# Warming products, casts, first queries and a norm put in another order at the head of a decoder kernel

## The chip, the cores and the metric

The kernel runs on all 8 cores of one Trainium2 chip (two dies of four cores). Each core computes two of the 16 sequences, with the same program and no exchange between cores. The metric is the device time of the slowest core in microseconds (us), the median of several runs. A profile is one execution, shown for its slowest core unless another is named.

## The reference

The input x has 16 sequences of 256 tokens with 128 features; a context has 64 tokens with 64 features for each sequence. Three blocks, each on a normalized x and added to it:

```
def _layernorm(x): return (x - mean(x)) / sqrt(var(x) + 1e-5)      # over the 128 features
x = x + attn(_layernorm(x))            # 16 heads of 8, banned: j > i; q = x Wq^T, k = x Wk^T, v = x Wv^T; then Wo
x = x + xattn(_layernorm(x), ctx)      # causal self attention with biases, plus cross attention to ctx; then Wp, bp
x = x + layers(_layernorm(x))          # 6 layers: local attention (16 heads of 64, window 32) and a gated FFN
```

Nearly all the time goes into the six layers. The change touches only the start of the first block: the norm of x, the projections to queries, keys and values, and the scores of the first two units.

## The kernel before

The kernel has three stages, one after the other: `attention_blocks` (the first two blocks, to about 137 us), `transformer_layers` (the six layers) and `add_and_store`. Each engine runs a program written out by hand; the order of its work is the order of its statements, and engines wait for each other on semaphores (`wait_ge` stops all that is queued behind it on its engine, `then_inc` signals).

`attention_blocks` goes over 40 units. A unit is two heads of one sequence: units 0 to 7 are the first block of sequence 0, 8 to 15 the first block of sequence 1, the others the second block. A unit is worked on as a pipeline: TensorE makes the scores (`scores`: a causal mask through the bf16 identity, line 824, then queries times keys, lines 828 and 830), VectorE takes maxima (`highest`, lines 668 and 669), ScalarE the exponentials (line 515), TensorE turns the probabilities over (`turn`, line 860), ScalarE and VectorE copy them out, TensorE multiplies them with the values (`mix`). Scores, projections and crossings share two PSUM banks pairwise in turn, so the scores of unit 1 also need the first projection's bank to be read out.

Ahead of the units stands the head of each engine's program:

- SP (the DMA queue) issues the loads in one order: x of sequence 0, identity, first weights (`w_first_in`), x of sequence 1, head scales, causal mask, the remaining weights, and more (lines 397 to 415).
- VectorE finds the moments of both x (`find_moments`, lines 576 and 580) and normalizes both (`norm`, line 586), clears parts of a padded buffer (lines 684 to 686), waits for the first projection and lays out the queries in two pairs (`take_queries(0, 0)` and `(0, 2)`, lines 592 and 595, two instructions each). Unit 0 needs the first pair, unit 1 the second.
- ScalarE computes the roots of the variances (`take_roots`, lines 453 and 456), copies the turned tokens (`take_tokens`, line 462), then keys and values (lines 468 and 474), and then casts the causal mask to bf16 and the identity to bf16 and to a rounded fp32 (lines 529 to 531); TensorE waits for all three casts (`consts_set`) before the first scores.
- TensorE multiplies a tile of ones by itself `WARM` = 20 times into a PSUM bank that nobody reads (line 964, two instruction pairs each), then turns the normalized tokens over (`turn_tokens(0)`, line 769), projects them (`project(0)`, lines 778 to 781) and enters the loop over the units. `turn_tokens(1)` comes with unit 1.
- GpSimd clears buffers (lines 420 to 434), the last of them once all queries of both sequences are laid out.

In the transformer layers three lines matter for reading the time: 1739 (the first projection of a group), 1521 (VectorE lays out turned keys and queries, `laid_k` and `laid_q`, in SBUF) and 205 (GpSimd computes the low part of the next layer's weights, `t_wqk_lo`).

Of the kernel before, what the change touches and what calls it, by code (L numbers as in the profile page):

```python
# [8 lines left out]
P = 128  # L9
# [12 lines left out]
LN_EPS = 1e-5  # L22
MASKED = -1e30
VEC = 16
WARM = 20

def spans(*widths):
# [230 lines left out]
def attention_blocks(nc, c, x_in_dram, ctx_dram, w_attn, w_layers, x_out, t_layer):  # L259
# [29 lines left out]
    with ExitStack() as ctx:  # L289
# [7 lines left out]
        ident, ident_r, ident_b = t_layer.ident, t_layer.ident_r, t_layer.ident_b  # L297
# [4 lines left out]
        causal32 = sb("causal32", [P, P])  # L302
        causal = sb("causal", [P, P], BF16)
# [144 lines left out]
        def _(act):  # L448
            def take_roots(p):

                act.wait_ge(stated, 2 * p + 2)
                tiles = slice(2 * (p % 2), 2 * (p % 2) + 2)
                nc.scalar.activation(rstd[:, tiles], moments[:, tiles, 1:2].rearrange("p t o -> p (t o)"), ACT.Ln,
                                     bias=eps[:, 0:1]).then_inc(logged, 1)
                act.wait_ge(logged, p + 1)
                nc.scalar.activation(rstd[:, tiles], rstd[:, tiles], ACT.Exp, scale=-0.5).then_inc(rooted, 1)

            def take_tokens(p):

                act.wait_ge(h_sum, p + 1)  # L460
                to = t_layer.x[:, p % 2, :] if p >= 4 else h_t[:, tokens_of(p % 2)]
                nc.scalar.copy(to, p_prob[:, 0, 0:T]).then_inc(h_set, 1)
# [56 lines left out]
            nc.scalar.preload_act_table_set(LOG_EXP)  # L519
            act.wait_ge(eps_set, 1)  # L520
            take_roots(0)
            take_tokens(0)
            take_roots(1)
            act.wait_ge(w_first_in, 16)
            take_keys(0)
            take_values(0)
            act.wait_ge(ident_in, 16)
            act.wait_ge(causal_in, 16)
            nc.scalar.copy(causal[:], causal32[:]).then_inc(consts_set, 1)
            nc.scalar.copy(ident_b[:], ident[:]).then_inc(consts_set, 1)  # L530
            nc.scalar.copy(ident_r[:], ident[:]).then_inc(consts_set, 1)

            for u in range(UNITS):
                if u in TOKENS_AT:
# [37 lines left out]
        def _(dve):  # L572
# [10 lines left out]
            def norm(p, src):  # L583
                dve.wait_ge(rooted, p + 1)
                for t in tiles_of(p % 2):
                    last = nc.vector.tensor_scalar(xn[:, t, :], src[:, t, :], moments[:, t, 0:1],
                                                   rstd[:, t:t + 1], ALU.subtract, ALU.mult)
                last.then_inc(normed, 1)

            def take_queries(p, n):  # L590

                nc.vector.tensor_scalar(q_m[:, n, tokens_of(p % 2)], slot_of("project", p)[:, 0, 0:T],
                                        bias(B_Q if p >= 2 else B_ZERO), head_of[:, n:n + 1], ALU.add, ALU.mult)
                n += 1
                nc.vector.tensor_scalar(q_m[:, n, tokens_of(p % 2)], slot_of("project", p)[:, 0, 0:T],
                                        bias(B_Q if p >= 2 else B_ZERO), head_of[:, n:n + 1], ALU.add, ALU.mult)\
                    .then_inc(operands, 1)
# [81 lines left out]
            for s in range(2):  # L679
                dve.wait_ge(x_in[s], 16)  # L680
                find_moments(s, x)
                norm(s, x)
            xs = t_layer.xs
            nc.vector.memset(xs[:, :, 0:FRONT], 0.0)
            nc.vector.memset(xs[:, :, FRONT + T:], 0.0)
# [2 lines left out]
            dve.wait_ge(heads_in, 16)  # L688
            dve.wait_ge(projected, 1)
            take_queries(0, 0)  # L690
            take_queries(0, 2)

            for u in range(UNITS):
# [45 lines left out]
        def _(pe):  # L739
# [211 lines left out]
            def stage_taken(u):  # L951
# [7 lines left out]
                if u in TOKENS_AT:  # L959
                    pe.wait_ge(h_set, TOKENS_AT[u] + 1)  # L960

            pe.wait_ge(ones_made, 1)
            for n in range(WARM):
                nc.tensor.matmul(p_out[:, 0, 0:P], ones, ones, start=True, stop=True)
            pe.wait_ge(ident_in, 16)
            turn_tokens(0)
            pe.wait_ge(w_first_in, 16)
            project(0)
            pe.wait_ge(consts_set, 3)
            for u in range(UNITS):  # L970
                scores(u)
                stage(u)
                if u >= 3 and u % 2:
                    mix(u - 3)
                stage_taken(u)
                if u and not turns_at_end(u - 1):
                    turn(u - 1)
                if is_cross(u):
                    shift(u)
                if u == 3:  # L980
                    pe.wait_ge(w_rest_in, 48)
                kind, n = behind.get(u, ("", 0))
                if kind == "project":
                    project(n)
                elif kind == "cross":
                    project_cross(n)
                elif kind == "weights":
                    free_slot("weights", n)
                    pe.wait_ge(t_layer.w_in, 16)
                    multiply_weights(nc, t_layer, n, [slot_of("weights", n)[:, half, :] for half in range(2)])  # L990
                elif kind == "bias":
                    free_slot("bias", n)
                    sum_bias(nc, t_layer, slot_of("bias", n)[:, 0, :])
                if turns_at_end(u):
                    turn(u)
# [1122 lines left out]
```

## Time and profile before

| | |
|---|---|
| median of 3 runs | 633.09 us (630.89, 633.09, 633.59) |
| the profiled execution | 634.36 us, span of its slowest core 632.5 us |
| spans of cores 0 to 7 | 624.0, 627.8, 631.9, 628.1, 627.9, 625.7, 632.5, 623.5 us |
| TensorE busy (matmul / weight load) | 92% / 73% |
| VectorE, ScalarE, GpSimd busy | 71%, 59%, 52% |
| mean granted TensorE clock of cores 0 to 7 | 0.985, 0.975, 0.973, 0.975, 0.975, 0.986, 0.970, 0.983 |

Rows of a timeline give the start, the duration, the engine (PE is TensorE's matmul, PEld its weight load, DVE VectorE, ACT ScalarE, POOL GpSimd, SPq the DMA queue), the line, the operation, what it writes and reads, and in brackets how long the engine was idle before and what ended that.

### The profile page before, as it was taken

Reading aid. Unit: us, or ns where it says so; the run is one execution under the profiler, and the core shown is the slowest. Engines: PE = TensorE matmul, PEld = TensorE weight load, DVE = VectorE, ACT = ScalarE, POOL = GpSimd, SP = SyncE. Lnnn points to the kernel's source line nnn. Section 1 sums busy time; section 2 is a strip of 40 time slices with the busy share of each in tenths; the row PEclk is TensorE's granted clock in tenths of the full one; section 3 lists DMA queues with packets and bytes.
Section 4 is the critical chain, followed back from the end, with each engine's and each line's share of the span. In section 5 each row is a group of like instructions: output and inputs, shape, how many; then the busy total and the mean of one; then the engine's idle time right before and its main releaser. Section 6 shows DMA issues by size and latency. Waiting matters only on the chain. (4 is left out here: it accounts for less than half of the span.)

```text
span 632.5 us, 14625 instructions; the slowest of 8 cores (623.5 to 632.5 us)
## 1 busy us (share of the span) xinstructions
PE 584.2 (92%) x5470; PEld 461.1 (73%) x5470; DVE 448.6 (71%) x904; ACT 372.4 (59%) x730; POOL 329.8 (52%) x314
## 2 busy tenths in 40 slices
PE   8998998978999998979989999899998999999875
PEld 6666675666778787867868788687887878778653
DVE  4577755739895786867869678686786868868622
ACT  3576766636663746637557574666847657475512
POOL 2360000009594772957937777287763977549300
PEclk9799999998899999979999999999999999999997
DMA  8300000015222045130261303513045230402200
GB/s 204 101 3 1 2 2 1 1 36 194 79 67 68 2 114 193 50 85 2 68 238 33 103 1 96 211 42 94 1 117 190 51 86 15 119 3 68 67 1 17
DMA packets 33061, 44.65 MB, mean 71 GB/s; under 512 B 5344, under 2 KB 31968, under 8 KB 32224
## 3 DMA queue, kind: packets, MB, share of 16 engines
q1 hardware_dynamic: 19168, 31.13, 17.4%
q10 hardware_dynamic: 13824, 12.59, 6.0%
q8 instruction: 44, 0.72, 0.5%
q14 instruction: 25, 0.20, 0.1%
HBM read 18.27 MB, written 0.26 MB: 29 GB/s over the span
## 5 line engine op out<-in xcount | busy, mean ns | idle before, releaser
L1164 POOL TENSOR_TENSOR f_sqs<-f_sq 128x256 f32<-128x256 f32 x96 | 78.5, 823 | 150.1 <-ACT f_sq L1288 148.8
L1174 POOL TENSOR_TENSOR f_rot<-f_up,f_vp 128x512 f32<-128x512 f32 x96 | 130.4, 1369 | 19.1 <-DVE f_laid_k L1521 18.7
L1884 PE MATMUL f_plast<-t_y_t,t_w_vo 128*128 128x256 f32 x384 | 90.4, 380 | 0.8 <-ACT t_y_t L1336 0.8
L1181 POOL TENSOR_TENSOR f_prob<-f_prob,f_rden 128x512 f32<-128x512 f32 x48 | 52.5, 1096 | 69.7 <-DVE f_rden L1543 69.7
L1510 DVE TENSOR_TENSOR f_up<-f_pqk,t_straight 128x512 f32<-128x512 f32 x96 | 65.6, 684 | 28.1 <-ACT f_sq L1288 15.3
L1884 PEld LDWEIGHTS f_plast<-t_y_t,t_w_vo 128*128 128x128 f32 x384 | 72.7, 190 | 11.2 <-ACT t_y_t L1336 1.4
L1288 ACT ACTIVATE f_sq<-f_pqk 128x512 f32<-128x512 f32 x96 | 57.1, 596 | 40.0 <-PE f_pqk L1741 36.3
L1739 PE MATMUL f_pqk<-f_xs_hi,t_wqk_hi 128*128 128x256 f32 x192 | 64.4, 336 | 1.1 <-DVE f_vp L1511 1.0
L1511 DVE TENSOR_TENSOR f_vp<-f_pqk,t_crossed 128x512 f32<-128x512 f32 x96 | 65.1, 678 | 0.0
L1783 PE MATMUL f_plast<-f_sqs,t_head_ones 128*128 128x256 f32 x192 | 58.3, 396 | 2.1 <-POOL f_sqs L1164 2.0
L1322 ACT ACTIVATE f_prob<-f_pscore 128x512 f32<-128x512 f32 x48 | 28.8, 599 | 48.0 <-PE f_pscore L1837 47.8
L1866 PE MATMUL f_pscore<-f_prob_t,t_xw 64*128 64x256 f32 x384 | 54.4, 401 | 2.7 <-DVE t_y_t L1550 2.7
L515 ACT ACTIVATE a_prob<-a_ps,a_negmax 128x128 f32<-128x128 f32 (+1 forms) x128 | 47.1, 427 | 16.3 <-DVE a_negmax L669 10.9
L1740 PE MATMUL f_pqk<-f_xs_lo,t_wqk_hi 128*128 128x256 f32 x192 | 54.6, 284 | 0.0
L1521 DVE SCALAR_TENSOR_TENSOR f_laid_k<-f_rn,f_rot 128x512 f32<-128x512 f32 x48 | 42.6, 888 | 16.8 <-ACT f_rn L1300 9.5
L1741 PE MATMUL f_pqk<-f_xs_hi,t_wqk_lo 128*128 128x256 f32 x192 | 54.5, 284 | 0.0
L1828 PE MATMUL f_pscore<-t_k_pairs,t_q_pairs 128*32 128x128 f32 x1536 | 52.1, 279 | 0.0
L1532 DVE TENSOR_REDUCE f_negmax<-f_pscore 128x8 fp32r<-128x512 f32 x48 | 33.1, 689 | 23.8 <-PE f_pscore L1828 23.4
L1866 PEld LDWEIGHTS f_pscore<-f_prob_t,t_xw 64*128 64x128 f32 x384 | 34.0, 186 | 16.1 <-issue 8.0
L1739 PEld LDWEIGHTS f_pqk<-f_xs_hi,t_wqk_hi 128*128 128x128 f32 x192 | 36.5, 190 | 11.7 <-DVE f_vp L1511 7.3
L1828 PEld LDWEIGHTS f_pscore<-t_k_pairs,t_q_pairs 128*32 128x32 f32 x1536 | 43.9, 114 | 0.8
L1538 DVE TENSOR_REDUCE f_den<-f_prob 128x8 f32<-128x512 f32 x48 | 32.5, 678 | 12.7 <-ACT f_prob L1322 12.5
(199 smaller groups left out, 1249.7 us busy)
## 6 DMA issues: line engine op xcount, KB each, us to landing
t_raw<-w_layers SPq DMA_DIRECT2D x6, 2632.0 KB, 11.1
t_k_pairs<-f_laid_k SPq DMA_DIRECT2D x192, 64.0 KB, 2.1
t_q_pairs<-f_laid_q ACTq DMA_DIRECT2D x96, 128.0 KB, 2.2
a_w<-w_attn SPq DMA_DIRECT2D x1, 576.0 KB, 5.1
t_trig<-consts SPq DMA_DIRECT2D x1, 512.0 KB, 6.4
a_x<-x SPq DMA_DIRECT2D x2, 128.0 KB, 3.2
out<-stream SPq DMA_DIRECT2D x1, 256.0 KB, 2.3
a_w<-w_attn SPq DMA_DIRECT2D x1, 196.0 KB, 4.2
```

What stands on the lines that cost most here:

```text
L1164: nc.gpsimd.tensor_tensor(out=sqs[:, m % 2], in0=sq[:, m % 2, 0], in1=sq[:, m % 2, 1], op=ALU.add)\
L1174: nc.gpsimd.tensor_tensor(out=rot[:, k % 3], in0=up[:, m % 2], in1=vp[:, m % 2, ::-1, :], op=ALU.add).then_inc(rotated, 1)
L1288: nc.scalar.activation(sq[:, m % 2].rearrange("p a n -> p (a n)"), p_qk[:, m % 2, :], ACT.Square)\
L1510: nc.vector.tensor_tensor(out=up[:, m % 2], in0=src, in1=straight[:, slot, t], op=ALU.mult)
L1511: nc.vector.tensor_tensor(out=vp[:, m % 2], in0=src, in1=crossed[:, slot, t], op=ALU.mult).then_inc(scaled, 1)
L1739: nc.tensor.matmul(out, hi, xs_hi[:], start=True, stop=False)
L1740: nc.tensor.matmul(out, hi, xs_lo[:], start=False, stop=False)
L1741: last = nc.tensor.matmul(out, lo, xs_hi[:], start=False, stop=True)
L1783: nc.tensor.matmul(p_norm[:, t * T:(t + 1) * T], head_ones[:], sqs[:, m % 2, :], start=True, stop=True)\
L1828: last = nc.tensor.matmul(p_score[32 * c:32 * c + 32, j % 2, to].rearrange("p (h k) -> p h k", h=2), q_pairs[:, j, pair, at:at + WINDOW], ...
L1866: last = nc.tensor.matmul(out.rearrange("p (j a n) -> p j a n", j=QUADS, a=2), xw[keys, it % 2, w if odd else w + 2, :], prob_t[keys, :, 2 ...
L1884: last = nc.tensor.matmul(p_att, w_vo[:, layer_of(it) % 2, head, :], y_t[:, head, :], start=(head == 0), stop=(head == HEADS - 1))
```

## The change

Four edits, all at the head of the programs:

- TensorE: the 20 warming products become 9 ahead of the first transposes, 3 behind them (ahead of the wait for the first weights), 6 behind the first projection (ahead of the wait for the casts), and 3 in unit 1, behind the transposes of the second tokens and ahead of the wait for their copy: 21 in all.
- ScalarE: the identity is cast to bf16 between the first roots and the first token copy, to rounded fp32 behind that copy, and the causal mask is cast behind the second roots, ahead of the wait for the first weights. Each cast has the wait for its transfer ahead of it.
- VectorE: the norm of the second x moves from ahead of the first queries to between the first and the second pair of them.
- Nothing changes in the DMA queue and on GpSimd.

```diff
--- before.py
+++ after.py
@@ -22,7 +22,7 @@
 LN_EPS = 1e-5
 MASKED = -1e30
 VEC = 16
-WARM = 20
+WARM_FIRST, WARM_SECOND, WARM_THIRD, WARM_FOURTH = 9, 3, 6, 3
 
 
 def spans(*widths):
@@ -519,16 +519,16 @@
             nc.scalar.preload_act_table_set(LOG_EXP)
             act.wait_ge(eps_set, 1)
             take_roots(0)
+            act.wait_ge(ident_in, 16)
+            nc.scalar.copy(ident_b[:], ident[:]).then_inc(consts_set, 1)
             take_tokens(0)
+            nc.scalar.copy(ident_r[:], ident[:]).then_inc(consts_set, 1)
             take_roots(1)
+            act.wait_ge(causal_in, 16)
+            nc.scalar.copy(causal[:], causal32[:]).then_inc(consts_set, 1)
             act.wait_ge(w_first_in, 16)
             take_keys(0)
             take_values(0)
-            act.wait_ge(ident_in, 16)
-            act.wait_ge(causal_in, 16)
-            nc.scalar.copy(causal[:], causal32[:]).then_inc(consts_set, 1)
-            nc.scalar.copy(ident_b[:], ident[:]).then_inc(consts_set, 1)
-            nc.scalar.copy(ident_r[:], ident[:]).then_inc(consts_set, 1)
 
             for u in range(UNITS):
                 if u in TOKENS_AT:
@@ -679,7 +679,8 @@
             for s in range(2):
                 dve.wait_ge(x_in[s], 16)
                 find_moments(s, x)
-                norm(s, x)
+                if s == 0:
+                    norm(s, x)
             xs = t_layer.xs
             nc.vector.memset(xs[:, :, 0:FRONT], 0.0)
             nc.vector.memset(xs[:, :, FRONT + T:], 0.0)
@@ -688,6 +689,7 @@
             dve.wait_ge(heads_in, 16)
             dve.wait_ge(projected, 1)
             take_queries(0, 0)
+            norm(1, x)
             take_queries(0, 2)
 
             for u in range(UNITS):
@@ -959,19 +961,26 @@
                 if u in TOKENS_AT:
                     pe.wait_ge(h_set, TOKENS_AT[u] + 1)
 
+            def keep_warm(count):
+                for _ in range(count):
+                    nc.tensor.matmul(p_out[:, 0, 0:P], ones, ones, start=True, stop=True)
+
             pe.wait_ge(ones_made, 1)
-            for n in range(WARM):
-                nc.tensor.matmul(p_out[:, 0, 0:P], ones, ones, start=True, stop=True)
+            keep_warm(WARM_FIRST)
             pe.wait_ge(ident_in, 16)
             turn_tokens(0)
+            keep_warm(WARM_SECOND)
             pe.wait_ge(w_first_in, 16)
             project(0)
+            keep_warm(WARM_THIRD)
             pe.wait_ge(consts_set, 3)
             for u in range(UNITS):
                 scores(u)
                 stage(u)
                 if u >= 3 and u % 2:
                     mix(u - 3)
+                if u == 1:
+                    keep_warm(WARM_FOURTH)
                 stage_taken(u)
                 if u and not turns_at_end(u - 1):
                     turn(u - 1)
```

## Rows read from the trace of the kernel before

**Rows 1.** span and mean granted TensorE clock of two cores

```profile
core 1: 627.8 us, clock 0.975
...
core 6: 632.5 us, clock 0.970
```

**Rows 2.** timeline, core 6, opening: start us, us, engine, line, op

```profile
1.72 0.42 SPq L402 DMA_DIRECT2D a_w<-w_attn  x1
...
4.38 0.60 DVE L586 TENSOR_SCALAR t_y_t<-a_x,t_y_t 128x128 f32<-128x128 f32 x2 [0.67 <-ACT t_y_t L456]
...
8.47 0.38 PE L769 MATMUL a_ps<-t_ident,t_y_t 128*128 128x128 f32 x2
...
9.41 0.67 PE L778 MATMUL a_ps<-a_h_t,a_w 128*128 128x256 f32 x2 [0.55 <-ACT a_h_t L462]
...
11.10 0.55 DVE L592 TENSOR_SCALAR t_w_vo<-a_ps,a_w,a_head_of 128x256 f32<-128x256 f32 x1 [0.32 <-PE a_ps L781]
...
12.01 0.54 DVE L592 TENSOR_SCALAR t_w_vo<-a_ps,a_w,a_head_of 128x256 f32<-128x256 f32 x1
...
12.44 0.39 PE L824 MATMUL a_ps<-a_causal,t_ident_b 128*128 128x256 bf16 x2 [1.48 <-ACT t_ident_r L531]
...
13.71 0.29 DVE L668 TENSOR_REDUCE a_negmax<-a_ps 128x1 fp32r<-128x128 f32 x1 [0.71 <-PE a_ps L830]
```

**Rows 3.** stretches, TensorE of core 6: length, busy (x), granted clock, DMA share, GB/s

```profile
14.00:24.00 10.00, 9.54 (x41) 0.50 0.66 210
...
24.00:26.00 2.00, 2.00 (x28) 0.95 0.00 0
...
276.00:280.00 4.00, 2.06 (x7) 0.60 0.41 115
```

**Rows 4.** core 5: timeline, two rows; one stretch as in Rows 3

```profile
12.19 0.29 DVE L668 TENSOR_REDUCE a_negmax<-a_ps 128x1 fp32r<-128x128 f32 x1 [0.71 <-PE a_ps L830]
...
14.52 0.87 PE L860 MATMUL a_ps<-t_ident,a_prob 128*128 128x128 f32 x6 [0.81 <-ACT a_h_t L462]
...
14.00:24.00 10.00, 8.99 (x82) 1.00 0.69 230
```

**Rows 5.** first projection of the transformer layers: core 6, then core 5 (timeline)

```profile
139.79 0.36 PE L1739 MATMUL f_pqk<-f_xs_hi,t_wqk_hi 128*128 128x256 f32 x1
...
135.07 0.56 PE L1739 MATMUL f_pqk<-f_xs_hi,t_wqk_hi 128*128 128x256 f32 x1
```

**Rows 6.** line 964 in stretches of core 6: PE, then PEld

```profile
0.98:3.98 3.00, 3.00 (x14) 3.00 (x15) 1.00 0.70 83
...
7.14:8.64 1.50, 1.50 (x13) 1.30 (x12) 1.00 0.78 198
```

**Rows 7.** DMA issues, core 6, 0 to 12 us: KB each, us to landing

```profile
a_w<-w_attn SPq DMA_DIRECT2D x1, 196.0 KB, 4.2
t_ident<-consts SPq DMA_DIRECT2D x1, 64.0 KB, 3.4
```

**Rows 8.** timeline of core 6 while the clock is low

```profile
15.52 0.69 PE L769 MATMUL a_ps<-t_ident,t_y_t 128*128 128x128 f32 x2
...
20.15 1.54 PE L860 MATMUL a_ps<-t_ident,a_prob 128*128 128x128 f32 x6
...
21.48 1.06 PE L778 MATMUL a_ps<-a_h_t,a_w 128*128 128x256 f32 x2
...
24.29 0.54 DVE L592 TENSOR_SCALAR t_w_vo<-a_ps,a_w,a_head_of 128x256 f32<-128x256 f32 x1 [2.36 <-PE a_ps L781]
```

**Rows 9.** timelines around 273 us: core 6 (two rows), then core 1 (two rows)

```profile
273.89 5.35 POOL L205 TENSOR_TENSOR t_wqk_lo<-t_raw,t_wqk_hi 128x1024 fp32r<-128x1024 f32 x2 [1.89 <-ACT t_wqk_hi L199]
...
274.19 2.84 DVE L1521 SCALAR_TENSOR_TENSOR f_laid_q<-f_rn,f_rot 128x512 f32<-128x512 f32 x1
...
272.73 0.68 DVE L1521 SCALAR_TENSOR_TENSOR f_laid_q<-f_rn,f_rot 128x512 f32<-128x512 f32 x1
...
273.30 4.69 POOL L205 TENSOR_TENSOR t_wqk_lo<-t_raw,t_wqk_hi 128x1024 fp32r<-128x1024 f32 x2 [1.90 <-ACT t_wqk_hi L199]
```

## The prediction

> **What bounds the kernel now.** I read four things, in this order. First the spans of the cores: the time is that of the slowest of eight, which do the same work on other data. Core 6 takes 632.5 us, core 1 627.8, and the longer span goes with the lower granted clock [rows 1]. So part of the time is clock, not work. Second the opening of the slowest core, because the change is all in the first 18 us [rows 2]. The tokens of the first sequence are normalized at 4.98 (4.38 + 0.60), but TensorE, which multiplies ones by ones from 0.98 on [rows 6], turns them only at 8.47. Behind that stands one chain: projection at 9.41, first pair of queries on VectorE at 11.10, second pair at 12.01, and beside it ScalarE's casts. TensorE has had nothing for 1.48 us when the last cast (L531) lets it begin the first scores at 12.44, and VectorE takes the first maximum at 13.71. Third the granted clock: 0.50 from 14 to 24 us, that is 1.2 instead of 2.4 GHz, soon after that idle time, and 0.95 in the next 2 us [rows 3]. Core 5 is at 1.00 from 14 to 24 [rows 4]. Fourth, where that leads: the first projection of the transformer layers starts at 139.79 on core 6 and at 135.07 on core 5 [rows 5].
>
> One column is blind at one place. The clock shows 1.00 from the start, but the products tell otherwise: of their halves 14 fill the first 3.00 us, and later 13 fill 1.50 us [rows 6]. So a product (two halves) costs 0.43 us up to about 7 us, and from there about 0.21.
>
> **The sum, part by part, on core 6.**
>
> Fewer products at the head. Nine at 0.43 us end at 0.98 + 3.86 = 4.84. The tokens are there at 4.98. The identity takes 3.4 us to land and is issued ahead of the weights, whose issue is at 1.72, so it is there by 5.1 at the latest [rows 2, 7]. The transposes start at 5.05 instead of 8.47. They now run at the lower clock; the pair took 0.69 us at that clock and 0.38 at 8.47 [rows 2, 8]. From the pair's start to the projection it was 0.94 us (8.47 to 9.41); with 0.31 more the projection could start at 6.30. Its weights land at 1.72 + 4.2 = 5.9, just in time.
>
> Three products behind the transposes. They lie beside ScalarE's copy, but at 0.43 us they need 1.28 from about 5.58, so TensorE is free at 6.86, 0.56 after it could have projected. That is a price of the edit. From the projection to its first reader it took 1.69 us at the upper clock (9.41 to 11.10) and 2.81 at the lower (21.48 to 24.29) [rows 2, 8]. The products' pace changed near 7.1; TensorE is nearly as full as before up to there, so I leave the change where it was. That makes 1.8, and the first queries start at 8.65 instead of 11.10.
>
> Six products behind the projection. From about 8.45 they take 1.28 us at 0.21, to 9.75. The scores of unit 0 could not start much earlier, as they need one pair of queries, 0.91 us (11.10 to 12.01), done at about 9.6. Cost up to 0.2.
>
> Casts on ScalarE. The last of them released TensorE at 12.44; now they stand in waits ahead of keys and values. The new wait for the identity (at most 5.1) has the first token copy behind it, which needs TensorE at 5.74 anyway. The new wait for the causal mask has keys and values behind it, needed from 8.6 on. The mask's landing has no row of its own here; it is a small transfer three places behind weights that land at 5.9, and for each 1 us that it came after 8.6 up to 1 us would be lost, less the 0.4 by which keys end before queries. I take nothing. The casts cost nothing while these waits cover them, and about 0.6 us (three steps of 0.2) if not. Next late for unit 0 are then the products, not ScalarE.
>
> Norm between the pairs of queries. Two instructions, 0.60 us [rows 2], now stand between the pair for unit 0 and the pair for unit 1; before, they sat ahead of both, in a wait for the projection, and cost nothing. VectorE is busy from 8.65 for 0.91 + 0.6 + 0.95, to 11.1, and the first maximum is queued behind it. TensorE gives the same: 9.8 and the 1.27 from its first score to that maximum (12.44 to 13.71) are 11.1. Unit 1's scores wait for the second pair, until 11.1 as well, still ahead of where they were. No DMA issue moves; SP's and GpSimd's queues keep their order. Together: 13.71 becomes 11.1, **2.6 us less**. Bounds by the same rows: 1.5 (projection wholly at the lower clock, 1.1 more) and 3.2 (without the queued products' 0.56).
>
> The last three products, and the clock. TensorE is idle for 0.81 us ahead of the first turn of probabilities on core 5 [rows 4]; three products at 0.21 are 0.64 and fit there. At 0.43 they would cost some 0.5. With the long idle gone I expect no fall of the clock. The worth of that is in the rows: from the first maximum to the first projection of the layers core 6 needs 139.79 - 13.71 = 126.08 us and core 5 135.07 - 12.19 = 122.88 [rows 2, 4, 5]. **3.2 us less.** Bounds: 0, if the clock falls all the same, and some 3.7, as core 5's own turns may hold waits that products now fill. I take core 5's figure, since it is the same work without the fall.
>
> Sum: -2.6 - 3.2 = **-5.8 us** on the span of 632.5. Cores that had less to lose gain less, but they end lower. The profiled execution took 634.36, 1.27 above the median of 633.09; I take the difference off the median: **627.3**.
>
> **What stays.** From the start of the layers on I let core 6 keep its 492.7 us. Core 1 shows what of that is not work: it ends 4.7 us earlier. The clearest piece is at one place: on core 6 GpSimd starts t_wqk_lo at 273.89, and VectorE's laid_q, from 274.19, takes 2.84 us; on core 1 laid_q starts at 272.73, ahead of GpSimd at 273.30, and takes 0.68 [rows 9]. Behind it, from 276 to 280, TensorE of core 6 is busy 2.06 of 4.00 us at a clock of 0.60 [rows 3]. The Trainium skill, SBUF — State Buffer, section "SBUF: two separate sides", says that VectorE and GpSimd take a shared pair of ports as an exclusive lock and the loser blocks for the whole instruction; 2.84 against 0.68 agrees with it.
>
> **Rivals.**
>
> 1. The clock falls all the same between 10 and 24 us, as maxima and exponentials leave TensorE waiting. Against: core 5 went through these units without a fall, and products are added. It gives back 3.2: 630.5.
>
> 2. The clock rises late, because transposes, or the hole from 4.84 to 5.05, keep it down. The projection is then 1.1 later and the six products end between 11.3 and 12.0 instead of 9.8, the first maximum is at about 12.9: 1.8 given back, 629.1. Against: the clock rose at 24 after six transposes from 20.15 and a projection from 21.48 [rows 3, 8]. The Trainium skill, TensorE: Matmul & The Clock Gate, section "PE-mode transpose", says that transposes do not bring the upper clock as products do, which would make it this rival; that rise does not fit the rule well.
>
> 3. No core meets the stall of [rows 9]. Core 6 would end up to 4.7 lower, about 4.3 by my estimate, since core 1 also differs otherwise: 623.0. All timings shift, so this is drawn anew; but all eight cores must miss it.
>
> 4. Slower than before, by the same stall at the other places where GpSimd splits a layer's weights. It decides where laid_q starts behind t_wqk_lo instead of 0.57 us ahead of it. Each more on the slowest core costs 4.3 to 4.7: one gives 631.6, two 635.9 to 636.7, three 640.2. For it: the cores will leave the first 24 us more nearly together, and so their transfers, on whose landing laid_q waits. Against: nothing there is edited.
>
> 5. The edit does not do what it says, if what the head waits for lands late: with the weights 1 us later than 5.9, 0.4 us are lost, as the products hide the rest. It goes with the forecast.
>
> **How the numbers follow.** Forecast, with its small delays: 0.70, own range 625.3 to 629.2. Rival 1: 0.08. Rival 2: 0.08. Rival 3: 0.07. Rival 4, one more: 0.04; two or more: 0.03. A measurement of this kernel can tell about 0.5% from no change, 3.2 us: below 629.9 is faster, above 636.3 slower. Forecast and rivals 2 and 3 are faster, 0.85, with a sliver of rival 1 0.86. The rest of rival 1 and one more stall are the same, 0.11. Slower: 0.03. The range goes up past rival 1 and down to the edge of rival 3, and leaves out rival 4 and most of 3: 623.3 to 630.9.
>
> **What would show it.** In the changed profile: first transposes near 5.0, first queries near 8.7, first maximum near 11.1 on the slowest core; no granted clock of 0.50 between 12 and 24 on any core; the first projection of the layers near 134.0. I am wrong if the first queries come after 9.5 (clock late), or if 0.50 appears again before 24. If the opening is as said and the end is not, more stalls of [rows 9], or none, have decided.

## The result and the profile after

The kernel became slower, by 0.6%. The changed kernel takes 638.23 us (median of 13 runs, 633.16 at the least); the kernel before, run beside it, 634.85 (median of 13, 630.89 at the least). The ratio is 1.0059, with a 95% interval of 1.0034 to 1.0084. The forecast was 627.3 us, a ratio of 0.991. The profiled execution of the changed kernel took 636.03 us, with a span of 634.2 us. (Both kernels also had a few executions far above their median, on disturbed dies; the ratios leave those out.)

The line numbers of the changed kernel are higher behind the edits: 1521 has become 1530, 1739 is 1748, the warming products are at 966.

First the spans of the cores (core, span, mean granted TensorE clock), which answer to [rows 1]:

```profile
core 0: 631.3 us, clock 0.978
core 1: 633.6 us, clock 0.981
core 2: 633.8 us, clock 0.978
...
core 5: 632.6 us, clock 0.978
core 6: 634.2 us, clock 0.976
core 7: 630.5 us, clock 0.978
```

Cores 3 and 4 stand at 628.8 and 628.9. Only core 2 and core 6 had a span above 630 before; now six cores have. The opening itself, the timeline of core 6 in the changed kernel (start, us, engine, line, operation), answers to [rows 2]:

```profile
0.98 4.21 PE L966 MATMUL a_ps<-t_y_t 128*128 128x128 f32 x18 [0.98 <-POOL t_y_t L420]
...
4.92 0.60 DVE L586 TENSOR_SCALAR t_y_t<-a_x,t_y_t 128x128 f32<-128x128 f32 x2 [0.66 <-ACT t_y_t L456]
...
5.67 0.57 PE L771 MATMUL a_ps<-t_ident,t_y_t 128*128 128x128 f32 x2 [0.48 <-DVE t_y_t L586]
...
6.07 0.83 PE L966 MATMUL a_ps<-t_y_t 128*128 128x128 f32 x6
...
6.79 0.67 PE L780 MATMUL a_ps<-a_h_t,a_w 128*128 128x256 f32 x2
...
8.17 1.50 PE L966 MATMUL a_ps<-t_y_t 128*128 128x128 f32 x12
...
8.75 0.55 DVE L592 TENSOR_SCALAR t_w_vo<-a_ps,a_w,a_head_of 128x256 f32<-128x256 f32 x1
...
9.67 0.59 DVE L586 TENSOR_SCALAR t_y_t<-a_x,t_y_t 128x128 f32<-128x128 f32 x2
...
11.16 0.29 DVE L668 TENSOR_REDUCE a_negmax<-a_ps 128x1 fp32r<-128x128 f32 x1
...
12.75 0.83 PE L966 MATMUL a_ps<-t_y_t 128*128 128x128 f32 x6
```

The first maximum comes at 11.16 instead of 13.71. The next fence is TensorE of core 6 by stretches (bounds and length, busy time, granted clock, DMA share, GB/s). Its first two rows answer to [rows 3], where the clock was 0.50 from 14 to 24:

```profile
12.00:24.00 12.00, 11.41 (x106) 1.00 0.79 243
24.00:26.00 2.00, 2.00 (x28) 1.00 0.01 4
...
354.00:357.00 3.00, 1.13 (x5) 1.00 0.45 118
357.00:360.00 3.00, 3.00 (x37) 0.60 0.10 35
```

No core shows a clock below 1.00 between 12 and 24 us. The first projection of the layers, for [rows 5], stands at 134.15 instead of 139.79 on core 6 (its timeline):

```profile
134.15 0.56 PE L1748 MATMUL f_pqk<-f_xs_hi,t_wqk_hi 128*128 128x256 f32 x1
```

So up to here 5.64 us were won on core 6. The last two rows of the stretches show where they went. One fixed instruction per group, ScalarE's exponential (line 1331, 1322 before), lets the lead of core 6 be followed:

| start of the same exponential, before / after | lead of the changed kernel |
|---|---|
| 244.54 / 239.14 | 5.4 |
| 286.12 / 281.24 | 4.9 |
| 358.30 / 357.02 | 1.3 |
| 363.49 / 363.22 | 0.3 |
| 397.02 / 397.56 | -0.5 |
| 588.95 / 588.48 | 0.5 |
| end of the span, 632.5 / 634.2 | -1.7 |

Between 286 and 364 the lead goes, 4.6 us of it, and another 2.2 in the last 45 us. What happens at 350 is seen best on core 7. First the kernel before, timeline of core 7:

```profile
347.48 1.89 ACT L199 CAST t_wqk_hi<-t_raw 128x2048 fp32r<-128x2048 f32 x1
...
347.82 0.69 DVE L1521 SCALAR_TENSOR_TENSOR f_laid_k<-f_rn,f_rot 128x512 f32<-128x512 f32 x1 [1.40 <-DMA t_q_pairs<-f_laid_q]
348.43 0.68 DVE L1521 SCALAR_TENSOR_TENSOR f_laid_q<-f_rn,f_rot 128x512 f32<-128x512 f32 x1
...
349.45 4.70 POOL L205 TENSOR_TENSOR t_wqk_lo<-t_raw,t_wqk_hi 128x1024 fp32r<-128x1024 f32 x2 [1.90 <-ACT t_wqk_hi L199]
```

Then the changed kernel, same core and view:

```profile
344.17 1.88 ACT L199 CAST t_wqk_hi<-t_raw 128x2048 fp32r<-128x2048 f32 x1
...
346.13 5.11 POOL L205 TENSOR_TENSOR t_wqk_lo<-t_raw,t_wqk_hi 128x1024 fp32r<-128x1024 f32 x2 [1.89 <-ACT t_wqk_hi L199]
346.29 2.75 DVE L1530 SCALAR_TENSOR_TENSOR f_laid_k<-f_rn,f_rot 128x512 f32<-128x512 f32 x1 [3.18 <-DMA t_q_pairs<-f_laid_q]
...
348.96 2.82 DVE L1530 SCALAR_TENSOR_TENSOR f_laid_q<-f_rn,f_rot 128x512 f32<-128x512 f32 x1
...
352.70 1.19 PE L1990 MATMUL f_pqk<-f_xs,t_mean_w 128*128 128x256 f32 x2 [5.21 <-DVE f_xs L1663]
```

`laid_k` and `laid_q` write buffers that earlier transfers to `t_k_pairs` and `t_q_pairs` read, so they wait until those have landed. One semaphore, `paired`, counts the landings of both, four transfers of keys and two of queries (6 times 16 increments). So `laid_k` waits for the queries too, though its own buffer is read by the keys' transfers alone, and the queries come last. Before, it came 0.34 us behind ScalarE's cast and was done long ahead of GpSimd. Now it comes 2.12 us behind the cast, 0.16 behind GpSimd's start, and takes 2.75 us instead of 0.69; `laid_q` takes 2.82. It is the stall of [rows 9] at another place, twice in a row. TensorE is left without work for 5.21 us, up to 352.70, and gets the low clock. In stretches of TensorE, core 7, before and then after:

```profile
345.00:349.00 4.00, 4.00 (x54) 1.00 0.45 134
349.00:353.00 4.00, 4.00 (x84) 1.00 0.69 199
```

```profile
344.00:350.00 6.00, 3.17 (x84) 0.99 0.29 81
350.00:354.00 4.00, 1.30 (x3) 0.50 0.45 124
```

Counted over the cores, a `laid_k` or `laid_q` of over 2 us stands at 270 to 274 us on three cores before (2, 5 and 6) and at 266 to 270 on five after (0, 1, 2, 5, 6). Near 350 there was **none before, and there is one on each of the eight cores after**, two on cores 1, 3 and 7.

The transfer is late by itself, not by its issue: ScalarE issues the first of its two halves 3.01 us ahead of the cast in both kernels (at 344.47 and 341.16). Tile `t_q_pairs`, these two issues, core 7, from 344.2 to 346 us before and from 340.9 to 342.7 after:

```profile
DMA to landing us min/median/max: 2.1/2.2/2.4
```

```profile
DMA to landing us min/median/max: 2.1/3.3/4.4
```

What lies in its way is in the DMA view, which lists the queues that had packets in flight in a stretch. Before, core 7, from 345 to 347 us there is no q8; from 347 to 347.4 there is (queue, packets, MB, share of the 16 engines). The two stretches in turn:

```profile
q10 hardware_dynamic: 279, 0.26, 37.6%
q14 instruction: 1, 0.01, 1.6%
```

```profile
q1 hardware_dynamic: 61, 0.06, 62.0%
q8 instruction: 1, 0.02, 20.7%
```

After, core 7, from 342.8 to 343.2 us:

```profile
q10 hardware_dynamic: 75, 0.07, 52.2%
q8 instruction: 1, 0.02, 28.4%
```

Queue q8 carries instructions: 44 packets and 0.72 MB over the whole run, in both kernels, so 16 KB each. One is in flight for 0.9 to 1.9 us in these two. Before, this one starts 0.34 us ahead of the cast, when the query transfer has nearly landed; after, 1.10 us ahead of it, in the middle of the transfer's second half. Beside it a DMA issue takes far longer, in both kernels: the longest by SP around this place is 1.77 us before and 2.11 after, where most take 0.58. Tile `t_k_pairs`, core 7 after, 342 to 346 us (min, median and max in ns):

```profile
L1134 SPq DMA_DIRECT2D t_k_pairs<-f_laid_k x4: 526/586/2110, 342.6 to 345.9; - x4
```

The start of this packet against the cast at about 350 us, and of `laid_k` against it (GpSimd starts at +1.96 in both):

| kernel, cores | packet of q8 | `laid_k` |
|---|---|---|
| before, all eight | -0.53 to -0.07 | +0.18 to +0.52 |
| after, cores 0, 1, 2, 5, 6, 7 | -1.20 to -1.06 | +1.56 to +2.12 |
| after, cores 3 and 4 | -0.19, -0.57 | +2.26, +1.97 |

Why has the packet moved? The page of both profiles gives the instructions (busy, share, count). Before, and then after:

```profile
PE 584.2 (92%) x5470; PEld 461.1 (73%) x5470; DVE 448.6 (71%) x904; ACT 372.4 (59%) x730; POOL 329.8 (52%) x314
```

```profile
PE 583.1 (92%) x5472; PEld 459.3 (72%) x5472; DVE 451.4 (71%) x904; ACT 372.2 (59%) x730; POOL 330.3 (52%) x314
```

Core 7, stretches from the start of the span to the packet, before and after (for each engine in turn, PE, PEld, DVE, ACT and POOL, the busy time and the number of instructions; then clock, DMA share, GB/s):

```profile
0.00:347.14 347.14, 321.62 (x3019) 249.69 (x3020) 249.51 (x543) 211.40 (x450) 164.95 (x160) 0.98 0.24 72
```

```profile
0.00:343.07 343.07, 318.37 (x3018) 246.20 (x3019) 250.28 (x543) 210.87 (x449) 163.96 (x160) 0.99 0.25 72
```

That is 6039 and 6037 in all. On the 16 cores of these two profiles it is 6035 to 6045: the same place in TensorE's program, and four of the instructions ahead of it are now a warming product instead of the layers' own work. My **theory**: each later fetch begins four instructions sooner in the layers' work, and at one place that is enough. The **rivals**: the cores leave the opening more nearly together (my prediction's own reason), the lead of 5 us shifts the layers against the loads, or the new order of casts, queries and norm does.

### The profile page after: what moved, and what is told of

It reads as the page before. It is cut to its first block and busy times, and to the rows that moved or that the text cites. A ratio compares the mean times of both kernels' runs of the same rounds, so it can differ in the third digit from the quotient of the medians.

```text
span 634.2 us, 14628 instructions; the slowest of 8 cores (628.8 to 634.2 us)
## 1 busy us (share of the span) xinstructions
PE 583.1 (92%) x5472; PEld 459.3 (72%) x5472; DVE 451.4 (71%) x904; ACT 372.2 (59%) x730; POOL 330.3 (52%) x314
## 5 line engine op out<-in xcount | busy, mean ns | idle before, releaser
L1893 PE MATMUL f_plast<-t_y_t,t_w_vo 128*128 128x256 f32 x384 | 92.9, 387 | 0.8 <-ACT t_y_t L1345 0.8
L1893 PEld LDWEIGHTS f_plast<-t_y_t,t_w_vo 128*128 128x128 f32 x384 | 74.5, 195 | 12.2 <-ACT t_y_t L1345 1.7
L1837 PE MATMUL f_pscore<-t_k_pairs,t_q_pairs 128*32 128x128 f32 x1536 | 53.5, 284 | 0.0
```

What stands on the lines that cost most here:

```text
L1837: last = nc.tensor.matmul(p_score[32 * c:32 * c + 32, j % 2, to].rearrange("p (h k) -> p h k", h=2), q_pairs[:, j, pair, at:at + WINDOW], ...
L1893: last = nc.tensor.matmul(p_att, w_vo[:, layer_of(it) % 2, head, :], y_t[:, head, :], start=(head == 0), stop=(head == HEADS - 1))
```

## The experiments

Ratios are to the kernel before, run beside each on the same chip, with a 95% interval. The experiments ran on three chips in three groups (the first four; the next four, from the late instruction to the shorter pieces; the last three), so ratios of different groups compare less sharply than those of one.

**One product less.** The changed kernel with 20 products:

```diff
-WARM_FIRST, WARM_SECOND, WARM_THIRD, WARM_FOURTH = 9, 3, 6, 3
+WARM_FIRST, WARM_SECOND, WARM_THIRD, WARM_FOURTH = 9, 3, 6, 2
```

> The changed kernel with the last of its 21 products left out (9, 3, 6, 2): TensorE's program then has as many instructions as before. Theory A (code position): what gave the gain back is the stall of laid_q or laid_k behind t_wqk_lo near 270 and 350 us, and it comes more often because one product more in all moves a 16 KB fetch of instructions (queue q8) ahead, into the transfer of queries that VectorE waits for. Then no core stalls near 350 here, and the median is 4 to 7 us below the kernel before, 626 to 629. Theory B (cores together): the stall comes because the eight cores leave the opening within 1 us of each other and their transfers meet. Then six or more cores still stall near 350 and the time is that of the changed kernel, 636 to 640. The opening is the same by both: t_k_pairs filled at 18.7 to 19.7 on all cores.

Measured: 630.21 us against 635.34, ratio 0.9919 (0.9880 to 0.9958). Spans are 619.2 to 625.6 us; the clearing behind the queries (line 434) comes at 18.8 to 19.8 us on all cores, as in the changed kernel. No core stalls near 350, five do near 270. Core 2, timeline of this kernel, shows `laid_k` 0.18 behind the cast again:

```profile
348.42 1.89 ACT L199 CAST t_wqk_hi<-t_raw 128x2048 fp32r<-128x2048 f32 x1
348.60 0.69 DVE L1530 SCALAR_TENSOR_TENSOR f_laid_k<-f_rn,f_rot 128x512 f32<-128x512 f32 x1 [1.24 <-ACT f_rn L1309]
```

The opening's whole gain is there, 5.1 us; the time itself is a little above the 626 to 629 that I had expected. The cores are as near together as in the changed kernel, and as early, so both rivals on timing lose their ground.

**One product more, in the kernel before.**

```diff
-WARM = 20
+WARM = 21
```

> The kernel before with 21 products at its head instead of 20, nothing else. Theory A: the fetch moves as in the changed kernel, cores stall near 350 us that did not before, 3 to 5 us more than before (637 to 640) and t_k_pairs still filled at 20 to 27 us, as spread as before. Theory B: cores are as spread as before, so no new stalls near 350 and within 1 us of the kernel before.

Measured: 643.50 against 635.34, ratio 1.0107 (1.0062 to 1.0153). Seven of eight cores stall near 355, three of them twice, though the opening is the old one (line 434 at 21.2 to 26.6 us). One product, some 0.2 us of work, costs 6.8 us by the ratio, more than the 3 to 5 that I had expected. Core 7, timeline of this kernel:

```profile
355.39 5.11 POOL L205 TENSOR_TENSOR t_wqk_lo<-t_raw,t_wqk_hi 128x1024 fp32r<-128x1024 f32 x2 [1.89 <-ACT t_wqk_hi L199]
355.59 2.71 DVE L1521 SCALAR_TENSOR_TENSOR f_laid_k<-f_rn,f_rot 128x512 f32<-128x512 f32 x1 [3.22 <-DMA t_q_pairs<-f_laid_q]
```

**Wide products.** The changed kernel, the same columns in fewer instructions: 7 products of up to 512 columns instead of 21 of 128, so 56 instructions less on TensorE (the page shows 5444 matmuls and as many loads instead of 5472):

```diff
-WARM_FIRST, WARM_SECOND, WARM_THIRD, WARM_FOURTH = 9, 3, 6, 3
+WARM_FIRST, WARM_SECOND, WARM_THIRD, WARM_FOURTH = (4, 4, 1), (3,), (4, 2), (3,)
...
-            def keep_warm(count):
-                for _ in range(count):
-                    nc.tensor.matmul(p_out[:, 0, 0:P], ones, ones, start=True, stop=True)
+            def keep_warm(widths):
+                for k in widths:
+                    nc.tensor.matmul(p_out[:, 0, 0:k * P].rearrange("p (a n) -> p a n", n=P), ones,
+                                     ones.unsqueeze(1).broadcast_to([P, k, P]), start=True, stop=True)
```

> The changed kernel with its products made of up to 512 columns each: (4, 4, 1), (3), (4, 2), (3) times 128 columns, so the same columns of work in 7 products instead of 21, 14 products' instructions fewer ahead of everything. Theory A: all fetches of instructions come later in the program by about 56 instructions, some 3 us near the layers' weight preparations, behind the critical transfer in both of them: stalls near 270 and 350 become rare, median 622 to 628. Theory B: stalls as in the changed kernel, 636 to 640, less nothing. By either the opening stays (fill of t_k_pairs by 19.7), if wide products raise the clock as narrow ones do; if not, 0.50 shows between 12 and 24 us.

Measured: 626.59 against 635.34, ratio 0.9857 (0.9820 to 0.9894), spans 618.5 to 624.6. There is no such stall on any core, near 270 or near 350. The q8 packets have moved far the other way: at 343 us they start 2.20 to 2.92 us behind the cast, at 266 us 0.05 ahead of it to 0.57 behind. Core 7 of this kernel, timeline:

```profile
342.79 1.89 ACT L199 CAST t_wqk_hi<-t_raw 128x2048 fp32r<-128x2048 f32 x1
342.97 0.69 DVE L1531 SCALAR_TENSOR_TENSOR f_laid_k<-f_rn,f_rot 128x512 f32<-128x512 f32 x1 [1.23 <-ACT f_rn L1310]
...
344.75 4.69 POOL L205 TENSOR_TENSOR t_wqk_lo<-t_raw,t_wqk_hi 128x1024 fp32r<-128x1024 f32 x2 [1.89 <-ACT t_wqk_hi L199]
```

This version beats both kernels.

**The changed kernel again**, unedited, beside these three.

> The changed kernel once more, beside the others on one chip. Both theories: 3 to 5 us above the kernel before, stalls near 350 us on most cores, opening as in its first profile (t_k_pairs by 19.7).

Measured: 641.94, ratio 1.0072 (1.0030 to 1.0113), with stalls near 350 on seven cores. Against the kernel with 20 products, in the same group, that is 1.5%, some 9.7 us.

**An instruction late in the program.** If position decides and not the opening, four instructions put in at another place, ahead of 350 us, must do the same. The kernel before, with a one-column product doubled at the sum of the biases (an idle spot at about 123 us):

```diff
                 elif kind == "bias":
                     free_slot("bias", n)
+                    nc.tensor.matmul(slot_of("bias", n)[:, 0, 0:1], t_layer.raw[:, W_1[0]:W_1[0] + P],
+                                     t_layer.raw[:, W_VEC[0] + 5:W_VEC[0] + 6], start=True, stop=True)
```

> The kernel before, its 20 products untouched, with one single-column product of the layer's bias sum done twice at about 125 us: one fp32 product more in TensorE's program, at a place far behind the opening, worth about 0.1 us of work. Theory A (code position): all that counts is one product's instructions ahead of 270 us, so the stalls near 350 us come as with 21 products at the head, and the time is 4 to 9 us above the kernel before (637 to 645). Rival C (the opening's timing): the extra product matters because it shifts the opening against the granted clock, so here nothing changes: within 1 us of the kernel before.

Measured: 643.88 against 636.01, ratio 1.0128 (1.0062 to 1.0194). The opening is unedited and unchanged (line 434 at 20.8 to 26.1), and seven of eight cores stall near 350. Core 0 shows the addition itself and what it brings, in two pieces of its timeline:

```profile
123.56 0.28 PE L993 MATMUL a_ps<-t_raw 128*128 128x1 f32 x2
...
348.93 5.11 POOL L205 TENSOR_TENSOR t_wqk_lo<-t_raw,t_wqk_hi 128x1024 fp32r<-128x1024 f32 x2 [1.89 <-ACT t_wqk_hi L199]
349.02 2.82 DVE L1523 SCALAR_TENSOR_TENSOR f_laid_k<-f_rn,f_rot 128x512 f32<-128x512 f32 x1 [3.11 <-DMA t_q_pairs<-f_laid_q]
```

An addition of 0.28 us at 123 us takes the place of the 21st warming product. What happens in the opening is no part of the cause.

**The two halves of the change, each with 20 products.** The split alone (9, 3, 6, 2; casts, queries and norm in their old order), and the order alone (all 20 at the head).

```diff
-WARM = 20
+WARM_FIRST, WARM_SECOND, WARM_THIRD, WARM_FOURTH = 9, 3, 6, 2
```

> Only the split of the warming products, with 20 in all (9, 3, 6, 2); casts, queries and second norm in the order of before. The program has as many TensorE instructions as before. By my sum the head costs about 0.6 less gain here, as the casts end behind keys and values and release the scores (some 0.6 us later), and the clock holds: 3 to 5.5 us below the kernel before.

> Only the reordering of casts, first queries and second norm, with the 20 products at the head as before. TensorE turns the first tokens as late as before (7 to 8.5 us), the idle time behind the projection is shorter by 0.3 us at most. If the products' split makes the gain, this is within 1.5 us of the kernel before and the clock still falls to 0.50 between 12 and 24 us on most cores; if the idle time was only just too long, the clock may hold on some cores and the median comes down by 1 to 3 us.

Measured against 636.01: the split alone 631.72, ratio 0.9951 (0.9911 to 0.9992), the order alone 633.00, ratio 0.9970 (0.9930 to 1.0011). Together they gave 0.9919. So about 0.5% comes with the split; the order's 0.3% isn't told from nothing by itself. With the order alone line 434 still comes at 20.9 to 26.4 us: four of the eight cores fall to the low clock in the opening (seven did before). With the split alone two do. No core of either stalls near 350.

Over eight profiled executions the count is this. Kernels with 20 products of 128 columns (before and three of these): near 350 no core of 32 stalls, near 270 19 do. Kernels with 21 (after, after again, and the two additions to the kernel before): near 350 29 of 32, near 270 17. The product decides the place at 350 and leaves the one at 270 as it was.

The start of `laid_k` behind the cast tells more than the stalls do. Near 350 it is at most 0.53 us on all 32 cores with 20 products and 1.18 to 2.42 on all 32 with 21. And over all profiles of this document, all cores and both places, a stall follows wherever it is 1.37 us or more, and nowhere at 1.36 or less: up to there `laid_q`, 0.61 later, still starts about when GpSimd does, at +1.96, or ahead of it. The three cores of the 32 that do not stall have 1.18, 1.24 and 1.30. Near 270 `laid_k` comes at 0.65 to 1.83 in the kernels of either count, astride that limit, and there the draw of each run decides.

**Shorter pieces on GpSimd.** The other end of the mechanism: the changed kernel, with 21 products, and `t_wqk_lo` in pieces of 256 columns instead of 1024:

```diff
-    cols = slice(half * INNER, (half + 1) * INNER)
-    nc.gpsimd.tensor_tensor(out=t.wqk_lo[:, layer % 2, cols], ...).then_inc(t.lo_made, 1)
+    for part in range(4):
+        at = half * INNER + part * (INNER // 4)
+        cols = slice(at, at + INNER // 4)
+        last = nc.gpsimd.tensor_tensor(out=t.wqk_lo[:, layer % 2, cols], ...)
+    last.then_inc(t.lo_made, 1)
```

> The changed kernel (21 products, fetch in the bad place) with GpSimd's t_wqk_lo made in four pieces of 256 columns for each half instead of one of 1024. If the stall is VectorE locked out for one whole GpSimd instruction (2.36 us), laid_k and laid_q now wait for a piece at most, 0.7 us instead of 2.8, TensorE idles less than 1.5 us and the clock falls on fewer cores: 630 to 635, at least 4 us below the changed kernel beside it (638 to 642). If the landing of the queries alone makes the stall, pieces change nothing: 638 to 642.

Measured: 635.70 against 636.01, ratio 0.9987 (0.9951 to 1.0023); beside the changed kernel's 1.0072 (of the first group) that is 0.85% less, some 5 us, and just above the 630 to 635 that I had expected. Core 3, timeline of this kernel, where `laid_q` meets GpSimd:

```profile
347.61 0.69 DVE L1533 SCALAR_TENSOR_TENSOR f_laid_k<-f_rn,f_rot 128x512 f32<-128x512 f32 x1 [2.84 <-DMA t_q_pairs<-f_laid_q]
347.79 6.35 POOL L207 TENSOR_TENSOR t_wqk_lo<-t_raw,t_wqk_hi 128x256 fp32r<-128x256 f32 x8 [1.89 <-ACT t_wqk_hi L199]
348.22 1.22 DVE L1533 SCALAR_TENSOR_TENSOR f_laid_q<-f_rn,f_rot 128x512 f32<-128x512 f32 x1
```

`laid_k` is as late as before (2.84 us of waiting for the landing), but the meeting costs 0.54 us and not 2.1. So of the 1.5% between 21 and 20 products about half goes with the block behind GpSimd and not with the late landing. GpSimd pays for it, about 6.3 us for the pieces instead of 5.1. This one doesn't reach the kernel with 20 products, and why is not settled; the landing is still late, and TensorE of core 3 is busy 2.45 of 4.00 us from 348 to 352, though at the full clock.

**Back to the old position.** Wide products, and 14 one-column products at the biases, which gives TensorE's later program the count of the changed kernel again:

```diff
                     free_slot("bias", n)
+                    for _ in range(14):
+                        nc.tensor.matmul(slot_of("bias", n)[:, 0, 0:1], t_layer.raw[:, W_1[0]:W_1[0] + P],
+                                         t_layer.raw[:, W_VEC[0] + 5:W_VEC[0] + 6], start=True, stop=True)
```

> The wide-product kernel (opening unchanged from it) with one single-column product of the layer's bias sum done 14 times more at about 119 us, so that from there on TensorE's program is as long as in the changed kernel. About 1 us of added work. Theory A: the fetches of instructions are back where the changed kernel has them; the stalls near 270 and 350 us return on most cores and the median goes from 626.6 to 636 to 643. If the wide kernel is faster because 7 products are less than 21, it keeps its time but for the 1 us: 626 to 629.

Measured: 645.82 against 634.98, ratio 1.0200 (1.0150 to 1.0249). The stalls are back: near 350 on six of eight cores, near 275 on three. Not all of the loss is theirs. The first projection of the layers comes at 137.5 to 141.4 us instead of 133.0 to 135.1, so the additions cost about 5 us as work where I had allowed 1, and the time is above the 636 to 643 that I had expected. So the stalls that came back confirm the theory, and the time alone would not.

**Wide products in the kernel before**, 5 of 512 columns instead of 20 of 128:

```diff
-            for n in range(WARM):
-                nc.tensor.matmul(p_out[:, 0, 0:P], ones, ones, start=True, stop=True)
+            for n in range(WARM // 4):
+                nc.tensor.matmul(p_out[:, 0].rearrange("p (a n) -> p a n", n=P), ones,
+                                 ones.unsqueeze(1).broadcast_to([P, 4, P]), start=True, stop=True)
```

> The kernel before with its 20 products made as 5 of 512 columns, so the same columns, 15 products' instructions less ahead of everything, and casts, queries and norm as before. Theory A: fetches move out of both transfers, the stall that three cores had near 273 us goes, 3 to 5 us less than the kernel before (630 to 633) with the late opening kept: t_k_pairs filled between 20 and 27 us. If only the opening counts: within 1 us of the kernel before.

Measured: 630.40 against 634.98, ratio 0.9940 (0.9912 to 0.9967), with no stall on any core, though three of them run from 12 to 24 us at 0.72 and one at 0.57. So wide products are worth 0.6% in the old opening. Not all of that need be the position, since four cores keep the full clock here and only one did before. The change to the opening on top of it brings another 0.8% by the ratios of two groups (0.9857 to 0.9940, 5.3 us).

**Wide products and shorter pieces together**, in the changed kernel.

> Wide products and GpSimd's t_wqk_lo in pieces of 256 columns. The wide kernel has no stall left in its profile, so by Theory A the pieces have nothing to save: within 1.5 us of 626.6. Should pieces also free VectorE elsewhere in each weight preparation, 622 to 625.

Measured: 629.29 against 634.98, ratio 0.9921 (0.9892 to 0.9951). I had expected the time of wide products alone, within 1.5 us of 626.6, and it is 2.7 above (0.9857 there, in another group). Where nothing stalls the pieces bring nothing, and they make GpSimd slower. That could also be why shorter pieces with 21 products stayed above the kernel with 20; no run separates it.

## Why the prediction was wrong

**The opening: the time right, with two terms off against each other.** Products to 4.84, measured 5.19 (0.98 + 4.21). Transposes 5.05, measured 5.67: not TensorE, but the tokens made them late, normalized from 4.92 instead of 4.38 behind ScalarE's root; on the core where they were first they start at 5.04. Projection 6.86, measured 6.79, as the clock rose sooner than I left it: the six halves at 6.07 take 0.83 us, 0.14 each, where the 18 at the head took 0.23 each. So the transposes were 0.62 late and the earlier clock gave it back, and that the two cancel was luck. First queries 8.65, measured 8.75; first maximum 11.1, measured 11.16. On the other seven cores it is 10.2 to 11.1.

**The clock: right.** From the first maximum to the first projection of the layers I took 122.88 us; it is 134.15 - 11.16 = 122.99. In the four profiles with this opening and narrow products 31 of 32 cores stay at 1.00 from 12 to 24 us; the one that does not, core 1 with the shorter pieces, is at 0.86. Rival 1 fell with it. Rival 2 fell too: the first maximum would have come at 12.9. The row behind it is the same 0.83 at 6.07: on core 6 the products right behind the two transposes already run at the faster pace. The Trainium skill, TensorE: Matmul & The Clock Gate, section "PE-mode transpose", says that transposes do not bring the upper clock as products do. This row does not decide on it, since 18 halves of products ran ahead of the two transposes; it shows only that these did not hold the rise back.

**The step that failed is the first sentence of "What stays": "From the start of the layers on I let core 6 keep its 492.7 us."** It takes 634.2 - 134.15 = 500.05 us, 7.3 more. 4.6 of them went between 286 and 364 us, where the new stall and its clock are, 2.2 in the last 45 us, and 0.5 in the rest. With it failed the argument that I set against rival 4, "nothing there is edited", and so the chance of 0.03 for slower. Nothing is edited there, but the edit in the opening moved the piece of the program that is fetched there. I counted the 21st product as some 0.2 us of work hidden in a wait; it was four instructions ahead of all the rest. With 20 products (0.9919) the layers kept what the opening had won.

**Rival 4 named the right stall and the wrong reason.** "The cores will leave the first 24 us more nearly together": with 20 products they do, and no core stalls near 350; with 21 in the kernel before they don't, and seven do. Its price of 4.3 to 4.7 us for a stall fits (4.6 on core 6). I also priced it as a draw on one core, though the time is that of the slowest of eight. What struck was no draw: it struck all eight at the same place.

**The base.** The kernel before took 634.85 here, and 634.98 to 636.01 beside the experiments, against the 633.09 from which I reckoned. So 1.8 us of the miss are from there. The forecast as a ratio, 627.3 / 633.09 = 0.9909, is what the changed kernel with one product less gave (0.9919).

Of the stall itself [rows 9] said all that was needed, and the runs add a second side: `laid_k` or `laid_q` takes 2.45 to 2.89 us when it starts behind GpSimd and 0.69 when not, and 1.2 to 1.3 with short pieces. The Trainium skill, SBUF — State Buffer, section "SBUF: two separate sides", says that of VectorE and GpSimd on their shared pair of ports the one that comes second waits for the whole of the other's instruction. The trace agrees: with pieces a quarter as long the wait went from 2.1 us to 0.54, about a quarter.

**What stays open.** How the fetch holds up the rest. Near 350, on all 48 cores of the six profiles whose program has the changed kernel's length there (5472 matmuls), `laid_k` starts 1.2 to 1.5 us behind the end of the q8 packet, on cores 3 and 4 of the changed kernel (1.4 and 1.5) as on the others. So the landing follows the end of the packet, wherever it starts. The late transfer's own issues are no longer than usual (0.54 to 0.63 us). Of the 16 increments by which its landing is signalled, 15 have come by 0.29 us ahead of the cast on all eight cores of the changed kernel, and the last one comes 1.44 to 2.14 behind it; with 20 products of the same opening all 16 have come by 0.20 ahead. That speaks for one part of the transfer being held up where the data move, and not for the issue; no experiment separates them. Nor is it known why a packet that starts 0.19 ahead of the cast holds the landing up with 21 products and one that starts 0.06 to 0.86 ahead doesn't with 20. Near 270 `laid_k` starts 1.6 to 2.2 behind the packet's end in every kernel of either count. In the wide kernels TensorE has started 6116 to 6155 matmuls and loads at the packet near 350, not 6035 to 6045, so a fixed count isn't the whole rule of the fetch. And I did not follow the 2.2 us at the end of core 6: its clock is 0.84 from 600 to 610 where it was 1.00, but other cores show the like in either kernel.

## What to carry to other kernels

A hand-ordered kernel with a thin race anywhere (here VectorE starts its second layout 1.02 us ahead of GpSimd, 348.43 against 349.45) can be thrown by a change in the number of instructions ahead of it; here four were enough. Before an edit is judged, time it at two or three instruction counts (one idle product more, one less); if the time jumps by more than the edit could bring, the count is speaking. Idle work can be made of few wide instructions instead of many narrow ones: the 7 wide products kept the clock from 12 to 24 us on seven of eight cores, and took 56 instructions out of the program; here that also moved the fetch to a better place. The race itself is worth removing where it stands, since a stall costs 2 us of engine time and the clock behind it. Short pieces on GpSimd are one way. Another, not tried here, is a semaphore of their own for the keys' transfers, so that `laid_k` need not wait for the queries; `laid_q` still would.

## What the hardware showed that I had not expected

- TensorE's program comes in 44 packets of 16 KB, which the profile counts on the same 16 DMA engines as the data. One packet is in flight for 0.9 to 2.3 us over all profiles. Near 350 it starts after 6035 to 6045 of TensorE's matmuls and loads on all 80 cores of the ten profiles with narrow products or their late replacement, and where `laid_k` is late it follows the packet's end by 1.2 to 1.5 us.
- One more product of about 0.2 us cost 6.8 us in the kernel before, and one of 0.28 us at 123 us cost 8.1, by the ratios.
- Products of up to 512 columns hold the clock nearly as well as those of 128: in the wide kernel seven cores stay at 1.00 from 12 to 24 us and core 6 is at 0.86. Line 434, behind the last queries, comes at 20.9 us at the latest (on core 6), against 26.3 before, and 19.6 and 21.5 in the two profiles of the changed kernel.
- TensorE of core 7, idle for 5.21 us up to 352.70, was at a granted clock of 0.50 from 350 to 354; on core 6 an idle time of 3.10 us, up to 355.87, was followed by 0.60 from 357 to 360. So the clock adds to what the stall itself takes.
